# Local attention: values projected in tiles of 128 tokens, odd ranges of keys copied by transfers, TensorE's step regrouped

**Profile.** How to read it: one execution, slowest core, us unless ns; L and a number is a source line. 1 busy time by engine, 2 the same in 40 slices (tenths; PEclk the granted TensorE clock), 3 DMA queues, 4 the chain that set the end, 5 groups by cost and what they waited for, 6 DMA issues and landing times. The chain is left out here.

```text
span 1093.2 us, 17856 instructions; the slowest of 8 cores (1074.8 to 1093.2 us)
## 1 busy us (share of the span) xinstructions
PE 879.0 (80%) x6139; PEld 486.7 (45%) x6139; DVE 680.3 (62%) x1670; ACT 541.5 (50%) x1507; POOL 259.0 (24%) x252
## 2 busy tenths in 40 slices
PE   2735427955939999998899899988998997997997
PEld 1435202323202223222356546655665565566575
DVE  4976697972947788731566365635644754664663
ACT  2501205653004555566577356735754763773772
POOL 0424192002000000000264024401630550450330
PEclk9967555876558999999799898979898998998997
DMA  4000004004540000000431052105211510610210
GB/s 113 20 0 1 1 0 138 0 1 114 59 45 1 1 1 2 1 1 1 119 84 36 1 127 70 34 1 121 71 27 41 137 30 0 157 41 1 56 35 5
DMA packets 31565, 46.26 MB, mean 42 GB/s; under 512 B 6587, under 2 KB 26980, under 8 KB 30580
## 3 DMA queue, kind: packets, MB, share of 16 engines
q1 hardware_dynamic: 29444, 44.07, 17.1%
q10 hardware_dynamic: 1968, 1.05, 0.4%
q0 software_dynamic: 64, 0.01, 0.0%
HBM read 24.31 MB, written 2.10 MB: 24 GB/s over the span
## 5 line engine op out<-in xcount | busy, mean ns | idle before, releaser
L836 DVE TENSOR_REDUCE part_max<-psum 128x1 f32<-128x512 f32 (+3 forms) x256 | 147.2, 634 | 49.6 <-PE psum L733 42.6
L829 ACT ACTIVATE weights<-psum 128x936 f32<-128x936 f32 (+3 forms) x128 | 110.9, 884 | 133.8 <-PE psum L755 119.8
L1199 ACT ACTIVATE probs<-psum,neg_max,q_scale 128x86 f32<-128x86 f32 (+5 forms) x320 | 130.1, 424 | 42.7 <-DVE neg_max L1278 42.7
L733 PE MATMUL psum<-k_all,q_all 96*128 96x512 bf16 (+3 forms) x256 | 103.1, 426 | 37.4 <-issue 13.7
L1249 DVE TENSOR_TENSOR products<-psum,tabs 128x464 f32<-128x464 f32 (+5 forms) x192 | 89.3, 526 | 64.2 <-ACT sq_k L1169 37.5
L1113 PE MATMUL psum<-turned_sb,v_win 86*64 86x54 f32 (+5 forms) x1280 | 96.8, 230 | 14.8 <-DVE turned_sb L1295 13.3
L1113 PEld LDWEIGHTS psum<-turned_sb,v_win 86*64 86x64 f32 (+5 forms) x1280 | 84.3, 141 | 50.2 <-DVE turned_sb L1295 47.4
L1334 POOL TENSOR_TENSOR probs<-probs,inv_sums 128x344 f32<-128x344 f32 (+5 forms) x96 | 62.5, 651 | 129.5 <-DVE inv_sums L1287 82.1
L1295 DVE COPY turned_sb<-psum 86x512 f32<-86x512 f32 (+5 forms) x96 | 57.2, 595 | 57.3 <-PE psum L1100 57.0
L1338 POOL MEMSET products<- 128x64 f32 x6 | 0.9, 152 | 383.4 <-POOLq L1821 252.9
L1041 PE MATMUL psum<-ys,w_qk 128*128 128x464 f32 (+5 forms) x192 | 75.9, 520 | 11.5 <-PEq L1362 9.1
(11 more groups left out here) (240 smaller groups left out, 1628.8 us busy)
## 6 DMA issues: line engine op xcount, KB each, us to landing
w_qk<-in_w_qk SPq DMA_DIRECT2D x6, 1024.0 KB
swapped<-products SPq DMA_DIRECT2D x32, 116.0 KB, 2.3
swapped<-products SPq DMA_DIRECT2D x32, 108.0 KB, 2.2
swapped<-products SPq DMA_DIRECT2D x32, 98.0 KB, 2.2
w_v<-in_w_v SPq DMA_DIRECT2D x6, 512.0 KB
wo<-in_w_out SPq DMA_DIRECT2D x6, 512.0 KB
swapped<-products SPq DMA_DIRECT2D x32, 90.5 KB, 2.2
swapped<-products SPq DMA_DIRECT2D x32, 81.5 KB, 2.2
```

The costliest lines, as they stand in the source:

```text
L733: mm = pe.matmul(bank[:, 0:keys], r.q_all[0:MAX_ROW, h, qt * P:(qt + 1) * P], r.k_all[0:MAX_ROW, h, kb * BT:kb * BT + keys], start=True, s ...
L829: act.activation(r.weights[:, i % 4, :, q0:BT], r.pairs[i % 2][:, :, q0:BT], ACT.Exp).then_inc(sem.exp_done, 1)
L836: dve.tensor_reduce(r.part_max[:, a, qt, kb:kb + 1], max_bank(m, i)[1][:, 0:max_keys(qt, kb)], AX.X, ALU.max).then_inc(sem.part_max_done, 1)
L1199: e = act.activation(r.probs[:, n % 3, part, g * kc:(g + 1) * kc], s_ps[part][:, g * kc:(g + 1) * kc], ACT.Exp, bias=r.neg_max[:, n % 2, i ...
```

**Starting point.**

| | us |
|---|---|
| time before, median of 3 runs | 1098.87 (1093.38 to 1113.15) |
| the profiled execution | 1095.02 |
| span of its slowest core (core 3) | 1093.2 |
| PE busy / PEld busy | 879.0 (80%) / 486.7 (45%) |
| DVE busy | 680.3 (62%) |
| ACT busy | 541.5 (50%) |
| POOL busy | 259.0 (24%) |
| L1053, value projections, PE, 160 instructions | 79.1 |
| L1113, attend matmuls, PE, 1280 instructions | 96.8 |
| L1087, score matmuls, PE, 1280 instructions | 66.4 |

**Reference program.**

```python
DIM, DEPTH, HEADS, DIM_HEAD, WINDOW, QK_SCALE = 128, 6, 16, 64, 32, 8.0
def attn_layer(x, Wqkv, qs, ksc, Wo):
    qkv = x @ Wqkv                          # [n,128] @ [128, 3*1024]
    q, k, v = jnp.split(qkv, 3, -1)
    q, k, v = (sh(q), sh(k), sh(v))         # 16 heads of 64
    q = l2norm(q) * qs
    k = l2norm(k) * ksc
    # rotary: q, k = q*cos*scale + rotate_half(q)*sin*scale, k with 1/scale
    out = local_attention(q, k, v)          # a query sees its own key and the 32 before it
    return out.reshape(b, n, INNER) @ Wo
for i in range(DEPTH):
    x = attn_layer(shift_tokens(x), ...) + x
    x = ffn_layer(shift_tokens(x), ...) + x
```

**Change tried.** A value tile now covers up to 128 tokens, from the first key of an even chunk; it serves that chunk and most of the next. The odd chunk's keys, which must start at partition 0 too, are copied from one or two such tiles by transfers inside SBUF (27 in six layers). There are 10, 10, 8, 8, 8 and 6 value tiles in the six layers, 50 in all in place of 80, and up to four are projected in a step, so that they are done in the first two or three steps; they use the banks of the scores too while those are free. The transfers stand on SyncE's queue after units 0 and 1, and the weights of the next layer move to units 2 to 7.

TensorE's step is regrouped: the first turn, the norms of k of unit t+3 (before: t+4, later in the step), projections, the second turn, the output projection, both mask matmuls, the scores, the attend matmuls. Scores and attend matmuls of the two heads now alternate (part 0, part 1, part 0, ...) where before all of one head came first. The orders on ScalarE and VectorE follow. Elsewhere three semaphores of the first block are renamed or merged.

```diff
...
         self.cols = self.pairs * self.kc
 
 
+        last = 2 * self.qc + WINDOW <= P
+        tiles = [(2 * j, self.key_start + 2 * j * self.qc) for j in range(self.pairs)]
+        self.v_slots = [(c, first, min(P, WIN - first)) for c, first in tiles]
+        if not last:
+            self.v_slots.append((self.chunks - 1, self.key_start + (self.chunks - 1) * self.qc, self.kc))
+        self.v_tiles = 2 * len(self.v_slots)
+
+
+        self.v_moves = []
+        for j in range(self.pairs if last else self.pairs - 1):
+            inner = min(P, 2 * self.qc + WINDOW) - self.qc
+            moves = [(2 * j, self.qc, 0, inner)]
+            if inner < self.kc:
+                moves.append((2 * j + 2, self.qc + inner - 2 * self.qc, inner, self.kc - inner))
+            self.v_moves.append((2 * j + 1, moves))
+
+
 LAYERS = [Layer(l) for l in range(DEPTH)]
...
             for t in range(TILES):
                 dve.scalar_tensor_tensor(r.x[:, t, :], r.a_out[:, t, :], r.rstd[:, t:t + 1], r.x[:, t, :], ALU.mult, ALU.add)
 
@@ -980,17 +997,15 @@
 
     k_banks, q_banks = (r.banks[0], r.banks[2]), (r.banks[1], r.banks[3])
     s_ps, t_ps, o_ps = r.banks[4:6], r.banks[6], r.banks[7]
-    VS = 2 * lay.chunks
-    v_done = sum(2 * LAYERS[i].chunks for i in range(l))
+    v_done = sum(LAYERS[i].v_tiles for i in range(l)) // 2
+    v_all = v_done + lay.v_tiles // 2
+    moved = sum(len(moves) for i in range(l + 1) for _, moves in LAYERS[i].v_moves)
     mask = slice(sum(LAYERS[i].cols for i in range(l)), sum(LAYERS[i].cols for i in range(l + 1)))
     STEPS = range(-4, UNITS + 1)
 
     def values_in(t):
 
-        return range(min(VS, 2 * (t + 4)), min(VS, 2 * (t + 4) + 2))
-
-    def values_by(t):
-        return (v_done + min(VS, 2 * (t + 5))) // 2
+        return range(min(lay.v_tiles, 4 * (t + 4)), min(lay.v_tiles, 4 * (t + 5)))
 
     def there(u):
         return 0 <= u < UNITS
@@ -1007,7 +1022,8 @@
         return range(min(UNITS - 1, max(0, 2 * (t - 4))), min(UNITS - 1, max(0, 2 * (t - 3))))
 
     def v_bank(j):
-        return (t_ps, o_ps)[j % 2]
+
+        return (*s_ps, t_ps, o_ps)[j % 4 if j < 8 else j % 4 + 2]
 
     with nc.Block() as block:
 
@@ -1024,11 +1040,22 @@
                                  r.products[src * HALF:(src + 1) * HALF, n % 2, 2:4, k0:WIN]
                                  ).then_inc(sem.swapped[n % 2], 16)
 
+            def move_values(j):
+
+                slot, moves = lay.v_moves[j]
+                for c, first, to, n in moves:
+                    for side in range(2):
+                        sp.wait_ge(sem.v_copied[side], v_done + c // 2 + 1)
+                    sp.dma_start(r.v_win[to:to + n, slot, :], r.v_win[first:first + n, c, :]).then_inc(sem.v_moved, 16)
+
             sp.wait_ge(sem.products_cleared, l + 1)
             for u in range(UNITS):
                 swap_halves(u)
-                if l + 1 < DEPTH and u < W_DMAS:
-                    load_weights(sp, r, sem, l + 1, u)
+                if u < 2:
+                    for j in range(u, min(3 * u + 1, len(lay.v_moves))):
+                        move_values(j)
+                elif l + 1 < DEPTH:
+                    load_weights(sp, r, sem, l + 1, u - 2)
 
         @block.tensor
         def _(pe):
@@ -1042,15 +1069,11 @@
                               ).then_inc(sem.projected, 1)
 
             def project_values(j):
-                half, c = j // lay.chunks, j % lay.chunks
-
-                if j >= 2:
-                    pe.wait_ge(sem.v_copied[j % 2], (v_done + j) // 2)
-                u = j // 2 - 4
-                if u > 0:
-                    pe.wait_ge(*((sem.turned_copied, 2 * unit(u)), (sem.out_copied, unit(u)))[j % 2])
-                first = k0 + c * qc
-                pe.matmul(v_bank(j)[0:kc, :], r.ys[:, first:first + kc], r.w_v[s][:, half * BT:(half + 1) * BT], start=True, stop=True
+                slot, first, n = lay.v_slots[j // 2]
+                half = j % 2
+                if j >= 4:
+                    pe.wait_ge(sem.v_copied[half], v_done + (j // 2 - 1 if j < 8 else j // 2))
+                pe.matmul(v_bank(j)[0:n, :], r.ys[:, first:first + n], r.w_v[s][:, half * BT:(half + 1) * BT], start=True, stop=True
                           ).then_inc(sem.v_made, 1)
 
             def norms_k(u):
@@ -1071,48 +1094,57 @@
                                    r.pair_sum[:, :], start=True, stop=True, skip_group_check=True)
                 mm.then_inc(sem.q_norm_made, 1)
 
-            def score(u, part):
+            def hide(u):
+
                 n = unit(u)
-                if part == 0:
-                    pe.wait_ge(sem.k_final, n + 1)
-                    pe.wait_ge(sem.summed, 2 * n + 2)
-
-                if u > 0:
-                    pe.wait_ge(sem.exponentiated, 2 * n - 1 + part)
-                bank = s_ps[part]
-                pe.matmul(bank[:, 0:lay.cols], r.ident_bf[:, :], r.mask_bf[:, mask], start=True, stop=False, skip_group_check=True)
-                rows = slice(64 * part, 64 * part + 64)
+                pe.wait_ge(sem.k_final, n + 1)
+                pe.wait_ge(sem.summed, 2 * n + 2)
+                for part in range(2):
+                    if u > 0:
+                        pe.wait_ge(sem.exponentiated, 2 * n - 1 + part)
+                    else:
+                        pe.wait_ge(sem.v_copied[part], v_done + min(4, lay.v_tiles // 2))
+                    pe.matmul(s_ps[part][:, 0:lay.cols], r.ident_bf[:, :], r.mask_bf[:, mask], start=True, stop=False, skip_group_check=True)
+
+            def score(u):
+                n = unit(u)
                 for c in range(lay.chunks):
                     jj, odd = c // 2, c % 2
-                    mm = pe.matmul(bank[64 * odd:64 * odd + qc, jj * kc:(jj + 1) * kc],
-                                   r.q_rot[rows, n % 2, s0 + c * qc:s0 + (c + 1) * qc],
-                                   r.k_rot[rows, n % 2, k0 + c * qc:k0 + c * qc + kc],
-                                   start=False, stop=True, skip_group_check=True)
-                mm.then_inc(sem.scored, 1)
+                    for part in range(2):
+                        rows = slice(64 * part, 64 * part + 64)
+                        mm = pe.matmul(s_ps[part][64 * odd:64 * odd + qc, jj * kc:(jj + 1) * kc],
+                                       r.q_rot[rows, n % 2, s0 + c * qc:s0 + (c + 1) * qc],
+                                       r.k_rot[rows, n % 2, k0 + c * qc:k0 + c * qc + kc],
+                                       start=False, stop=True, skip_group_check=True)
+                        if c == lay.chunks - 1:
+                            mm.then_inc(sem.scored, 1)
 
             def turn(u, part):
                 n = unit(u)
                 pe.wait_ge(sem.normalised, 2 * n + part + 1)
 
                 wait(pe, sem.turned_copied, 2 * n + part)
-                pe.wait_ge(sem.v_copied[0], values_by(u))
+                pe.wait_ge(sem.v_copied[0], v_all)
                 for g in range(lay.pairs):
                     mm = pe.transpose(t_ps[0:kc, g * P:(g + 1) * P], r.probs[:, n % 3, part, g * kc:(g + 1) * kc], r.ident[:, :])
                 mm.then_inc(sem.turned, 1)
 
-            def attend(u, part):
+            def attend(u):
                 n = unit(u)
-                pe.wait_ge(sem.turned_copied, 2 * n + part + 1)
-                if part == 0:
-
-                    wait(pe, sem.out_copied, n)
-                    pe.wait_ge(sem.v_copied[1], values_by(u))
-                head = 2 * u + part
+                pe.wait_ge(sem.turned_copied, 2 * n + 2)
+
+                wait(pe, sem.out_copied, n)
+                if u == 0:
+                    pe.wait_ge(sem.v_copied[1], v_all)
+                    pe.wait_ge(sem.v_moved, 16 * moved)
                 for c in range(lay.chunks):
                     first = c // 2 * P + c % 2 * 64
-                    mm = pe.matmul(o_ps[64 * part:64 * part + 64, c * qc:(c + 1) * qc], r.v_win[0:kc, c, head * DH:(head + 1) * DH],
-                                   r.turned_sb[0:kc, part, first:first + qc], start=True, stop=True, skip_group_check=True)
-                mm.then_inc(sem.attended, 1)
+                    for part in range(2):
+                        head = 2 * u + part
+                        mm = pe.matmul(o_ps[64 * part:64 * part + 64, c * qc:(c + 1) * qc], r.v_win[0:kc, c, head * DH:(head + 1) * DH],
+                                       r.turned_sb[0:kc, part, first:first + qc], start=True, stop=True, skip_group_check=True)
+                        if c == lay.chunks - 1:
+                            mm.then_inc(sem.attended, 1)
 
             def project_out(units):
                 for u in units:
@@ -1127,25 +1159,22 @@
 
             pe.wait_ge(sem.wD_loaded[s], 16 * W_DMAS * (l // 2 + 1))
             for t in STEPS:
+                if there(t):
+                    turn(t, 0)
+                if there(t + 3):
+                    norms_k(t + 3)
                 if there(t + 4):
```

(91 more changed lines are left out.)

5 lines of the change are left out of this document (2 added, 3 removed).

**Predicted.** It took TensorE to bound the local layers: 26.7 us from value tiles and up to 25 from alternating heads, about 52 us, of which 29 arrive by layer, 26 after transfer costs, giving 1073 us, range 1050 to 1092.

**After the run.** Slower: a run takes 6.5% more time than it did.

The changed kernel takes 1167.31 us (median of 4 runs, 1166.50 to 1168.28) against 1106.01 us for the kernel before in the same session. The ratio is 1.065, with a 95% interval of 1.060 to 1.070: slower by 6.5%.

What follows compares the result with a forecast made beforehand.

Steps and rivals of the forecast that it cites:

- faster by over 2%: Whole kernel: the case given chance 0.58, against 0.38 for within 2% and 0.04 for slower by over 2%.
- 4 to 6 us less: Local layers: about 6 us saved in each of the first two, 4 in each of the next three, 5 in the last.
- TensorE bounds the local layers before the change: Middle steps of the first local layer: TensorE busy all the time at full clock, ScalarE 7.5 us of 10, VectorE 6.5.
- Thirty value tiles go, 0.89 us each, 26.7 us: TensorE's value projections: thirty of 80 tiles go at 0.89 us each, 26.7 us if TensorE stays the bound.
- Alternating the heads saves about 20 ns for each attend matmul: TensorE's attend matmuls, 67 ns each: alternating heads saves about 20 ns each, up to 25 us over 1280.
- A step of 9.76 us can fall to about 7.5 us, by the sum of ScalarE's work: First two layers: with 7.5 us of ScalarE's work, less one value copy, a 9.76 us step can fall to about 7.5.
- 0.4 us of 6.52: Last layer: steps without values already take 6.52 us, waits among them, and were given 0.4 us of saving.
- The transfers cost 1 us in half the layers: SyncE's queue: new transfers stand ahead of the swaps of units 1 and 2, costing 1 us in half the layers.
- The strongest way to the other side: Transfers and weight loads delay swaps, scores wait 5 us every layer, bare turns cost more: 54 us against 52, about 1101 us.
- The bare second turn costs 0.5 us a step at the end of a layer: Last four steps of a layer: nothing stands between the two turns, so the copy between them shows, about 0.5 us each.

**Why the prediction was wrong.**

It said 1073 us, with 1050 to 1092 as its range, and faster by over 2% as the likeliest case. The change measured 1167.3 us, 6.5% slower. It had given each of the six layers 4 to 6 us less; from the first to the last they took 16.5 us more, 0.2 less, and 3.5, 20.8, 23.3 and 4.7 more, on the slowest core of each kernel.

**The main cause, in two parts.** The larger part is the new order of work on ScalarE and VectorE. Squares behind inversions and maxima behind keys made a ring of 10.1 us a step between the two engines. With only these two orders put back the kernel fell from 1.065 to 1.007 of the time before, and the first layer's step to 7.8 us. The squares are the larger share: with the transfers divided at other rows as well, putting back only ScalarE's order gave a step of 8.4 us and 0.985. The other part is the value transfers, whose row counts (74, 73, 79) put them on one or two DMA engines: a swap behind them took 15 to 17 us in place of 4.5 in three layers. With the same bytes divided at other rows the kernel went from 1.065 to 1.025. With both edits it took 1056.97 us, 0.966 of the time before.

**TensorE bounds the local layers before the change.** Right for the middle steps of the first layer: it was busy for 10.00 us of 10 there, and with the value tiles gone and every order kept the step fell from 9.76 to 8.65 us. So 1.1 of the 1.8 us of its two tiles arrived before the next bound showed.

**Thirty value tiles go, 0.89 us each, 26.7 us.** Right in the work: four tiles take 3.52 us in the new kernel (539.10 to 542.62), 0.88 each. Wrong in what it is worth by itself: with the value part alone, in the steps of before, the kernel took 1.066 of the time before. The slow transfers cost more than the tiles saved. With the same value part and the transfers divided at other rows, the fastest of four executions took 1104.55 us, against 1096 to 1104 us for four of the kernel before, so even then no gain shows. In the last layer of the run with the value part alone TensorE's clock fell to half behind steps with gaps, and on three of the eight cores it stayed there and made steps of 10.3 us out of 6.5; that the missing tiles brought this on is likely, and not tested. The page "TensorE: Matmul & The Clock Gate" of the Trainium skill, in its section on HAM oscillation, tells of kernels whose waits bring the clock down again and again. The changed kernel's first layer agrees: 0.66, 1.00 and 0.66 in three successive windows of 10 us. The long stretch at half clock is of another kind, as TensorE was busy for 10.00 us of 10 in it.

**Alternating the heads saves about 20 ns for each attend matmul.** Right in kind, and under-sized, as the 20 ns stood on no measurement: 67 ns became 35 ns, so 32 ns are saved, and the busy time of the group fell from 96.8 to 52.4 us.

**A step of 9.76 us can fall to about 7.5 us, by the sum of ScalarE's work.** This is the step that failed: the new step took 10.1 us, and in the last layer, where 0.4 us of 6.52 was to go, it took 7.52. A sum of busy times says how short a step could be with every operand ready, not how long the new order makes it. The prediction never followed the new order round from exponentials to exponentials. That walk can be made with the durations of the kernel before: exponentials 3.4, copy 0.5, inversions 1.8, first square 0.55, two products 1.2, turned copy 0.7, two products 1.1, keys and scale 0.8, maximum 0.7, together 10.7 us, some overlapping; 10.1 was measured. With the orders put back, the 7.5 was nearly met (7.8 at full clock), which is in part luck: the forecast's own terms, 7.46 us of ScalarE's work in 10 us less one value copy of 0.58, come to 6.7 us for a step of 9.76, and not to 7.5. Measured, it was again the ring that set it: 10.1 us less 2.6 us for the two pieces that left it is 7.5.

**The transfers cost 1 us in half the layers.** This failed by its size: it counted that they stand ahead of two swaps on one queue, and not how long each takes, which hangs on the number of engines that it gets. The strongest way to the other side had named this mechanism, held-up swaps, at 5 us in every layer. It was 12 us in the first, 11 in the fourth and 12.5 in the fifth for the swap of unit 2 alone (over the usual 4.5), 2.5 in the third, and next to nothing in the second and last.

**The bare second turn costs 0.5 us a step at the end of a layer.** Right in kind, too small in size: in the last four steps with a second turn in the first layer, TensorE stood idle for 0.44, 2.25, 0.83 and 0.83 us ahead of it.

How much of the 6.5% is the halved clock by itself stays open. TensorE's granted clock over the six layers was 0.93 before, 0.82 after, and 0.87 with both edits, and no run held it fixed. In the changed kernel's own steps it costs nothing, as the ring of 10.1 us has no TensorE work in it: the step took 10.13 us where the clock stood at 1.00 and where it stood at 0.66. With the transfers divided at other rows and both orders put back it does cost: a step of the first layer took 7.6 us at 1.00 and 9.1 us at 0.62, with TensorE busy all the time.

**What to carry to other kernels.**

When an engine that was full is relieved, the next bound can be no engine's sum but a ring through two or three of them, as here. Walk the new order once round, from an instruction to its next turn, with durations from the trace before. For a copy between partitions, look at the row count before the bytes: choose counts with a large divisor up to 16 (64, 75, 70+16) and not 73, 74 or 79, above all ahead of small urgent transfers on the same queue. And work taken from TensorE can be worth less than its time: here 1.1 us of 1.8 in a step, and the clock was lower afterwards.

**What the hardware showed that was not expected.**

- A transfer of 79 rows, 316 KB, kept the DMA share at 0.06, one engine of 16, and with 74 rows at 0.13, two. The same data as 75+6 rows let the swap behind it through in 4.3 us in place of 17.0.
- The queue of SyncE was held up too: issuing the two transfers of the second group in the fifth layer took 8.55 us, where the two of the first group had taken 1.47.
- Attend matmuls that alternate between two column halves of the array, over the same rows, take 35 ns each and not 67; score matmuls, which alternated between column halves before and now between row halves as well, went from 46 ns (16 in 0.73 us) to about 23 ns (32 in 0.74 us).
- TensorE at half clock can look full: 10.00 of 10 us busy at 0.50, for 30 us on end in the last layer of the run with the value part alone. Busy time has to be read with the clock beside it.
